# Second attention: the value products of two steps issued together at every even step, with four probability buffers and two bias staging buffers

**Profiler page.** How to read it: one execution, slowest core, us unless ns; L and a number is a source line. 1 busy time by engine, 2 the same in 40 slices (tenths; PEclk the granted TensorE clock), 3 DMA queues, 4 the chain that set the end, 5 groups by cost and what they waited for, 6 DMA issues and landing times. The chain is left out here.

```text
span 3830.7 us, 56448 instructions
## 1 busy us (share of the span) xinstructions
PE 3203.3 (84%) x18962; PEld 1276.6 (33%) x18962; DVE 2717.8 (71%) x5154; ACT 2340.2 (61%) x4193; POOL 196.0 (5%) x273
## 2 busy tenths in 40 slices
PE   5648999999999999996656659998998999899866
PEld 3312222222222222224443324444444443444422
DVE  5778888888888888854344458768696876868333
ACT  1216777777777777774332236776767677676644
POOL 2330000000000000002110200000000000000021
PEclk8869999999999999998668869999999999999979
DMA  4331010110101010000004488888797887876201
GB/s 126 104 92 37 10 39 15 33 37 9 37 9 37 12 39 9 5 1 17 0 0 146 144 286 272 276 270 285 253 303 253 278 276 256 292 260 231 78 11 44
DMA packets 364656, 467.27 MB, mean 122 GB/s; under 512 B 36896, under 2 KB 340096, under 8 KB 361344
## 3 DMA queue, kind: packets, MB, share of 16 engines
q1 hardware_dynamic: 363840, 462.58, 37.3%
q10 hardware_dynamic: 576, 1.57, 0.1%
HBM read 248.78 MB, written 214.70 MB: 121 GB/s over the span
## 5 line engine op out<-in xcount | busy, mean ns | idle before, releaser
L541 DVE TENSOR_REDUCE b_MX<-b_pS 128x2 f32<-128x1024 f32 x1024 | 1201.9, 1220 | 180.8 <-PE b_pS L460 180.8
L524 ACT ACTIVATE b_PT<-b_pST 128x512 f32<-128x512 f32 x2048 | 1063.9, 602 | 414.6 <-PE b_pST L479 414.4
L479 PE MATMUL b_pST<-b_QS,b_KS 98*128 98x512 bf16 (+1 forms) x2048 | 621.4, 385 | 6.5 <-ACT b_PT L524 6.3
L491 PE MATMUL b_pO<-b_PT,b_V 128*32 128x512 f32 x4096 | 545.5, 605 | 0.1
L964 DVE TENSOR_REDUCE f_MX<-f_pS 128x1 f32<-128x512 f32 (+3 forms) x896 | 472.3, 583 | 96.9 <-PE f_pS L834 94.7
L927 ACT ACTIVATE f_PT<-f_pST 128x768 f32<-128x768 f32 (+3 forms) x480 | 340.4, 718 | 299.5 <-PE f_pST L872 296.6
L930 ACT ACTIVATE f_PT<-f_pST 128x1024 f32<-128x1024 f32 (+2 forms) x448 | 371.0, 865 | 83.0 <-PE f_pST L860 81.7
L460 PE MATMUL b_pS<-b_KS,b_QS 64*128 64x512 bf16 x2048 | 332.6, 394 | 52.5 <-DVE b_MX L541 31.0
L479 PEld LDWEIGHTS b_pST<-b_QS,b_KS 98*128 98x128 bf16 (+1 forms) x2048 | 157.5, 97 | 616.6 <-ACT b_PT L524 529.0
L970 DVE CUSTOM_DVE_ANT_0 f_BD<-f_pS,f_BD 128x384 f32<-128x384 f32 (+2 forms) x512 | 255.9, 529 | 141.2 <-PE f_pS L840 123.0
L834 PE MATMUL f_pS<-f_KS,f_QS 96*128 96x512 bf16 (+3 forms) x896 | 278.2, 352 | 57.3 <-DVE f_RB L960 29.6
(11 more groups left out here) (202 smaller groups left out, 2846.4 us busy)
## 6 DMA issues: line engine op xcount, KB each, us to landing
f_BD<-RS SPq DMA_DIRECT2D x128, 768.0 KB, 5.3
PS<-f_BD SPq DMA_DIRECT2D x112, 768.0 KB, 5.8
RS<-f_RB SPq DMA_DIRECT2D x128, 512.0 KB, 6.2
f_REL<-PS SPq DMA_DIRECT2D x128, 512.0 KB, 8.7
QKS<-a_PARTS SPq DMA_DIRECT2D x32, 384.0 KB, 3.7
b_QS<-QKS SPq DMA_DIRECT2D x384, 32.0 KB, 2.1
QKS<-e_PARTS SPq DMA_DIRECT2D x32, 384.0 KB, 3.5
f_QS<-QKS SPq DMA_DIRECT2D x192, 64.0 KB, 5.5
```

The lines of the kernel that those rows point to most:

```text
L479: nc.tensor.matmul(pST[n % ST_BANKS][:, :], KS[u // UNITS % 2][rows, h, j * P:(j + 1) * P], QS[u % 4][rows, h, :], start=True, stop=True). ...
L491: ins = nc.tensor.matmul(pO[DP * h:DP * (h + 1), :], V[pair % 2][:, j, DP * h:DP * (h + 1)], PT[s % PTS][:, h, :], start=(j == 0), stop=(j ...
L524: nc.scalar.activation(PT[s % PTS][:, h, :], pST[(QUAD * s + h) % ST_BANKS][:, :], ACT.Exp).then_inc(exp_done, 1)
L541: nc.vector.tensor_reduce(part, bank[:, :, :], AX_X, ALU.max).then_inc(item_taken, 1)
```

**Timings so far.**

| | before |
|---|---|
| time, median of 3 (us) | 3833.32 |
| the profiled execution (us) | 3832.49 |
| its span (us) | 3830.7 |
| TensorE busy, share of the span | 84% |
| VectorE busy | 71% |
| ScalarE busy | 61% |
| granted TensorE clock, mean | 0.931 |
| `values` of the second attention (L885), 128x512: busy us / ns of one | 304.1 / 547 |

**Computes.**

```python
qkv = x @ w_attn
q, k, v = split heads
idx = arange(T)
rel = tril(idx[:, None] - idx[None, :])
rk, rv = embk[rel], embv[rel]        # tables have 256 rows
att = einsum('bhtd,bhsd->bhts', q, k) * scale + einsum('bhtd,tsd->bhts', q, rk)
att = where(idx[None, :] <= idx[:, None], att, -inf)
att = softmax(att, axis=-1)
y = einsum('bhts,bhsd->bhtd', att, v) + einsum('bhts,tsd->bhtd', att, rv)
y = y.transpose(0, 2, 1, 3).reshape(B, T, C) @ w_proj
```

**Change tried.** Before, each step `s` issues `values(s - 1)` after its two halves of scores. After it, even steps issue `values(s - 2)` and `values(s - 1)`, odd steps none. The probability buffers become four, the staging buffers of the bias two, and VectorE's copy to a staging buffer waits for the store two tiles earlier instead of four.

```diff
-    BANKS, PTS, RBS = 3, 3, 4
+    BANKS, PTS, RBS = 3, 4, 2
...
                     if at < 2:
                         scores(s, at)
-                    elif s:
+                    elif s and s % 2 == 0:
+                        values(s - 2)
                         values(s - 1)
                     for item in at_step[s][at]:
                         do_item(item)
+            values(len(steps) - 2)
             values(len(steps) - 1)
...
                     if g >= RBS and k == 0:
-                        dve.wait_ge(r_stored[g % 4], 16 * (g // 4))
+                        dve.wait_ge(r_stored[(g - RBS) % 4], 16 * ((g - RBS) // 4 + 1))
```

**Effect.** The edit cost 2.9% of the run time.

The changed kernel takes 3944.20 us (median of 4 executions, 3940.09 to 3946.94) where the kernel before takes 3833.70 us beside it: ratio 1.0287, 95% interval 1.027 to 1.0305. It is 110.5 us slower.

A forecast was written before the change was run, and what follows sets the result against it. It took TensorE and ScalarE together to bound units of I = 3, VectorE and TensorE to be nearly full in I = 0 to 2; 38 us lost and some 3 won gave 3868 us, range 3822 to 3910.

The forecast's parts named there:

- The direction: Whole kernel: slower than before, chance 0.67, against faster 0.22 and within 0.2% 0.11.
- the largest term: Units of I = 3: a pair loses 0.4 to 0.8 us, about 64 pairs, 26 to 51 us lost.
- The step that failed: Units of I = 0 to 2: fewer changes win 0 to 20 us, VectorE loses 0 to 15.
- The second failed step: Two staging buffers: copies wait for a store of 6.2 us, mostly long past; no size given.
- The gain from pairing: Value products, 192 pairs: one change fewer each way between full-array and 32-column work, 0.1 to 0.25 us a pair.

**Why the prediction was wrong.**

The prediction was 3868 us, range 3822 to 3910; the change took 3944.20 us. The direction was right, the size was not, and the largest term lay in the wrong units.

**The main cause.** Before, each step had one value product, which TensorE could work on while VectorE and ScalarE took what it had given them. With two in even steps and none in odd ones, TensorE has no value to fill its waits for PSUM banks in odd steps, and in even steps VectorE and ScalarE wait for it. The pairing alone, with the buffers as before, took 3917.85 us, 84 of the 110 us. It matters little whether the two values stand together: with scores and items between them the kernel took 3915.19 us. Nor does it matter that values come late: with one value in every step, each a step later than before, it took 3831.34 us, no slower than before. (That kernel also takes the finished output of a unit a step later; with the pairing this alone won nothing, 3926.86 us.) What the slow ones share and the fast ones lack is the uneven share. TensorE's idle time in the stage tells it too: 123.7 us before, 187.5 with the pairing alone, 163.1 with the two values of an even step apart, 119.9 with one value in every step, a step late.

**The step that failed: units of I = 0 to 2.** The prediction let these (a unit is 512 queries, and I counts their blocks from the first to the last) come out about even, 0 to 20 us won and 0 to 15 us lost by VectorE. With the whole change these units sum to 92.1 us more (15.6, 37.4, 39.1), with the pairing alone to 69.1 us. The prediction had read that TensorE (9.71 of 10 us) and VectorE (9.78) were both nearly full there, and still judged only that one block of values would cover what three banks hold for VectorE. It does not: with the pairing alone VectorE stood 0.87 and 1.00 us behind two such blocks of 1.92 us in a unit of I = 2, and two steps took 7.48 us where they took 6.78 before, with VectorE unbroken for 7.51 us. The reading was also of one stretch of I = 2: over whole units before the change VectorE was busy 26.25 of 28.43 us (I = 0), 35.53 of 41.42 (I = 1) and 44.24 of 50.58 (I = 2), TensorE 23.56, 36.73 and 46.41. That leaves each of them little time to make up a wait for the other.

**The second failed step: the staging buffers.** The prediction called the stores that two staging buffers have to wait for "mostly long past", from the landing time of 6.2 us alone, and put nothing for them into its sum. The two buffers alone took 3868.23 us, 35 us over before, with 42.4 us of VectorE waiting for stores. The landing time was right (6.3 us from the issue of a store to the copy that waited for it); what was left out is that the store is issued late, behind a load that itself waits for the store before it. The pairing alone and the two buffers alone cost 119 us together, the whole change 110. The difference lies mostly in the units of I = 1: 14.5 and 40.2 us more alone, 37.4 with both. What the fourth probability buffer does by itself no run shows; in units of I = 3 it changed nothing (48.3 us with four and with three).

**I = 3.** ScalarE's wait for scores behind a pair was foreseen, and it is there: 1.49 us where it was 0.36. The term was put at 26 to 51 us and measured 20.5. The prediction replayed one pair without ScalarE's other work, the runs of four band exponentials of 2.12 us, and counted 64 such pairs. One unit of the changed kernel, with eight such pairs, shows three waits of about 1.5 us for these scores, 4.4 us in all; behind each run of exponentials ScalarE goes on without a wait.

**The gain from pairing** was put at 0.1 to 0.25 us a pair. Two values took 1.07 us each and a pair takes 1.92 us, 0.22 us less, and busy time of the products fell by 35.1 us. Ends of matmuls are modelled; by starts, from the values to the scores behind them, it is 1.00 us for one value before and 1.85 for a pair, 0.15 us less. Either way the estimate held, but TensorE's time was saved where it was then spent waiting. The Trainium skill, TensorEngine Tiling (Array Packing), Key Properties, says that a change of tiling mode drains TensorE; the saving of 0.15 to 0.22 us a pair fits that, though no run shows the drain by itself.

**The clock** was in no term. In the stage it was granted 0.99 before and 0.96 after. Two neighbouring stretches of 5 us in a unit of I = 1 of the changed kernel show what came first, and below them is what TensorE and VectorE waited for there:

```profile
2865.00:2870.00 5.00, 2.41 (x19) 1.86 (x19) 2.53 (x10) 3.22 (x6) 0.00 (x0) 1.00 0.64 184
2870.00:2875.00 5.00, 3.05 (x14) 2.06 (x14) 2.52 (x5) 1.25 (x3) 0.00 (x0) 0.62 0.96 336
```

```profile
2870.24 0.66 PE L872 MATMUL f_pST<-ident,f_BD 128*128 128x128 f32 x4 [1.51 <-ACT f_BD L918]
...
2872.08 1.29 DVE L962 COPY f_RB<-f_pS 128x512 f32<-128x512 f32 x2 [3.42 <-DMA RS<-f_RB]
```

TensorE was busy 2.41 of 5 us, and in the next stretch the mean clock is 0.62, part of it at 1.2 GHz instead of 2.4. TensorE waited there for ScalarE's band exponentials, and VectorE for a store of the bias, so this fall cannot be put down to the pairing. Falls occur before the change too (0.96 in a unit of I = 1). Either part of the change brought more of them: in the stage the clock was 0.96 with the pairing alone and 0.97 with the two staging buffers alone. In a unit of I = 0 TensorE's busy time for the same 179 recorded matmuls went from 23.56 to 26.38 us as the clock went from 1.00 to 0.89, about as much as that unit grew (28.43 to 30.97 us). So waits cost a second time as slower matmuls. Of the 112.8 us by which the stage grew, 80.1 are idle time of TensorE and 32.7 busy time; no run separates the part of the clock from the waits. The Trainium skill, Perfetto Trace Analysis, Matmul Optimizations, says that the matmul engine scales its power with utilization, so that matmuls should run back-to-back in batches. The runs agree with the first half: the two kernels with 119.9 and 123.7 us of idle time in the stage had a clock of 0.99, the six with 153.6 to 203.8 us one of 0.96 to 0.98. A longer batch did not raise the clock here: with the pairing alone the values stand in blocks of 1.92 us instead of 1.07, TensorE's idle time grew to 187.5 us, and the clock was 0.96.

**What to carry to other kernels.**

In this kernel, where two or three engines are nearly full and joined by few buffers, independent matmuls were the filler that kept TensorE busy while the others worked. In a kernel of that kind, spread them evenly, and count what each step has left over when they are moved. A saving in the busy time of its value products (35.1 us here) was worth nothing while its neighbours waited for it longer than their buffers lasted. Before halving a staging buffer, follow the store that frees it back to its issue, through every wait ahead of it in the queue's program, and not only from issue to landing.

**What the runs showed that was not expected.**

A value product can stand a whole step later at no cost, even with three probability buffers: 0.9991 (0.998 to 1.0002). And moving ScalarE's output copy a step later, away from waits of 48.1 us in all, won nothing: its waits for scores grew from 411.6 to 469.0 us, and the kernel took 9 us more.
